# Scores of two heads as two half-depth products, in three self-attentions and a cross attention

**Profile.** The page is one execution under the profiler, slowest core; times in us unless marked ns, Lnnn a source line. Parts: engine busy times, 40 slices in busy tenths (PEclk is TensorE's granted clock), DMA queues, the critical chain, the costliest instruction groups (busy, mean ns, idle before and its releaser), DMA issues.

```text
span 978.5 us, 21520 instructions
## 1 busy us (share of the span) xinstructions
PE 899.2 (92%) x6712; PEld 736.2 (75%) x6712; DVE 619.8 (63%) x1689; ACT 527.7 (54%) x1526; POOL 239.6 (24%) x457
## 2 busy tenths in 40 slices
PE   5899978999999999999999979999799788888688
PEld 3677768888888888888888857877689466666565
DVE  4778756666666666666555268888553666766474
ACT  2577745555555555555555146776446286666241
POOL 3444320000000000000000143332147287776210
PEclk9999999999999999999999989999899899999996
DMA  7000000000000000000000200000312000000000
GB/s 278 1 1 0 0 1 1 2 1 2 0 0 0 0 0 0 0 0 0 0 0 0 77 35 1 0 0 0 108 28 53 25 2 0 0 0 0 22 1 22
DMA packets 9399, 16.15 MB, mean 17 GB/s; under 512 B 816, under 2 KB 5040, under 8 KB 8976
## 3 DMA queue, kind: packets, MB, share of 16 engines
q1 hardware_dynamic: 8400, 13.68, 4.1%
q0 software_dynamic: 960, 1.97, 0.9%
HBM read 13.61 MB, written 2.03 MB: 16 GB/s over the span
## 4 chain that ended last, share of the span: by engine, by line
PE 74%; ACT 8%; DVE 7%; issue 5%; POOL 2%; DMA 1%; ACTq 1%; DVEq 1%; POOLq 0%; SPq 0%
PE psum L681 9%; PE psum L693 9%; PE psum L549 9%; PE psum L661 5%; PE psum L663 5%; PE psum L662 4%; PE psum L653 4%; PE psum L569 4%; ACT arena L1048 4%; PE psum L646 3%; PE psum L587 3%; PE psum L621 2%; PE psum L762 1%; PE psum L840 1%; ACT arena L1051 1%
## 5 line engine op out<-in xcount | busy, mean ns | idle before, releaser
L1489 DVE TENSOR_REDUCE xnegmax<-psum 128x1 f32<-128x768 f32 x128 | 122.4, 956 | 138.5 <-PE psum L663 138.3
L1152 ACT ACTIVATE arena<-psum,xnegmax 128x768 f32<-128x768 f32 x128 | 115.5, 903 | 138.5 <-DVE xnegmax L1489 97.4
L549 PE MATMUL psum<-arena 128*128 (+2 forms) x768 | 186.0, 357 | 0.9 <-ACT arena L1051 0.2
L1836 POOL TENSOR_TENSOR arena<-arena,pack_a 128x256 f32 (+1 forms) x192 | 117.2, 613 | 136.4 <-PE psum L549 63.4
L1051 ACT ACTIVATE arena<-psum,arena 128x256 f32<-128x256 f32 (+1 forms) x256 | 112.3, 445 | 60.9 <-DVE arena L1359 27.7
L549 PEld LDWEIGHTS psum<-arena 128*128 128x128 f32 x768 | 121.7, 191 | 9.1 <-issue 2.8
L569 PE MATMUL psum<-pack_a,arena 128*128 128x128 f32 x704 | 109.1, 275 | 19.7 <-ACT arena L1058 13.8
L569 PEld LDWEIGHTS psum<-pack_a,arena 128*128 128x128 f32 x704 | 79.8, 141 | 39.7 <-ACT arena L1058 15.6
L681 PE MATMUL psum<-pack_a,arena 128*128 128x128 f32 x768 | 106.8, 275 | 0.2 <-ACT arena L1143 0.2
L661 PE MATMUL psum<-kv_high,xq_high 128*128 128x384 f32 x256 | 100.8, 394 | 3.3 <-DVE xq_low L1478 1.7
L1882 POOL COPY acur<-A_all 128x128 f32 (+1 forms) x18 | 5.2, 293 | 387.1 <-PE psum L646 387.1
(11 more groups left out here) (284 smaller groups left out, 1610.8 us busy)
## 6 DMA issues: line engine op xcount, KB each, us to landing
w1all<-in_w SPq DMA_DIRECT2D x1, 2048.0 KB, 9.8
arena<-in_w SPq DMA_DIRECT2D x1, 2048.0 KB, 9.3
pack_v<-in_pack_v SPq DMA_DIRECT2D x1, 1088.0 KB, 9.6
pack_l<-in_pack_l SPq DMA_DIRECT2D x1, 1079.5 KB, 12.7
pack_q<-in_pack_q SPq DMA_DIRECT2D x1, 1024.0 KB, 7.4
pack_f<-in_pack_f SPq DMA_DIRECT2D x1, 684.0 KB, 10.8
pack_a<-in_pack_a SPq DMA_DIRECT2D x1, 649.0 KB, 6.1
pack_b<-in_pack_b SPq DMA_DIRECT2D x1, 578.0 KB, 9.5
```

Of the source, the lines that this page charges most:

```text
L549: last = mm(bank[j][:, u * T:u * T + keys], qm[:, j, u * P:(u + 1) * P], kT[:, bass.ds(b * T, keys)], start=True, stop=not a.causal)
L1152: activation(xprob[:, u % 2, half * KEYS:(half + 1) * KEYS].rearrange("p (c w) -> p c w", c=2), src, ACT.Exp, bias=xnegmax[:, u % 2, half: ...
L1489: v.tensor_reduce(xnegmax[:, u % 2, half:half + 1], banks_pair(half), AX.XY, ALU.max, negate=True)\
L1836: pool.tensor_tensor(qm[:, j, :], qT[:, bass.ds(b * T, T)], headmask[:, bass.ds(g * HG + j, 1)].broadcast_to([P, T]), ALU.mult)\
```

**Starting point.**

- time, median of 3: 982.09 us (979.44 to 985.11)
- the profiled execution's own time: 980.29 us
- its span: 978.5 us
- PE (TensorE matmul) busy: 899.2 us, 92%
- DVE busy: 619.8 us, 63%
- ACT busy: 527.7 us, 54%
- POOL busy: 239.6 us, 24%
- granted TensorE clock, mean: 0.973
- chain that ended last: PE 74%, ACT 8%, DVE 7%

**Computes.**

```python
# first self-attention; the second has no causal mask, the third clips the scores to +-100 and adds floors
q, k, v = jnp.split(qkv, 3, axis=2)                       # 16 heads of 8
att = jnp.einsum('bhqd,bhkd->bhqk', q, k) * (1.0 / np.sqrt(HD))
att = jnp.where(causal[None, None], att, -jnp.inf)
att = jax.nn.softmax(att, axis=-1)
y = jnp.einsum('bhqk,bhkd->bhqd', att, v)
...
# cross attention: x is the context (512 tokens per batch), lat the latents (256 per batch), both normalised
q = lat @ Wq                                              # 16 heads of 64
kv_input = jnp.concatenate([x, lat], axis=1)              # 768 keys
k, v = jnp.split(kv_input @ Wkv, 2, axis=-1)
dots = jnp.einsum('bhid,bhjd->bhij', q, k) * scale
attn = jax.nn.softmax(dots, axis=-1)
out = jnp.einsum('bhij,bhjd->bhid', attn, v)
return out @ Wout                                         # after the heads are put together
```

**Modification.** In the cross attention, the plain keys and queries of a pair of heads are projected for each batch (`keys_queries`: 64 rows for one head, 64 for the other), and each score is one f32 product over 64 rows; two heads' products go to the two halves of the rows and to different banks. The split into high and low parts, the A matrices and their preparation are gone. A unit is now one tile of 128 queries for both heads. Two of the three evacuations of transposes are VectorE's, one is ScalarE's. In the self-attentions the features of q and k are reordered on the host, so that two heads of a pair lie in different halves of the rows; one GpSimd product masks the queries of both, and the two score products use 64 rows each. Their iterations go through the batches first and the head groups second.

```diff
# self-attention, TensorE
-                def scores(it, b, j, prev):
-                    pe.wait_ge(a.qm_ready, it * HG + j + 1)
+                def scores(it, b, pair, prev):
+                    pe.wait_ge(a.qm_ready, it * 2 + pair + 1)
...
-                        pe.wait_ge(a.exp_done, it * HG + j - 3)
+                        pe.wait_ge(a.exp_done, it * HG + 2 * pair - 2)
                     for u in range(2):
                         keys = P if a.causal and u == 0 else T
-                        last = mm(bank[j][:, u * T:u * T + keys], qm[:, j, u * P:(u + 1) * P],
-                                  kT[:, bass.ds(b * T, keys)], start=True, stop=not a.causal)
+                        for side in range(2):
+                            rows = slice(64 * side, 64 * (side + 1))
+                            last = mm(bank[2 * pair + side][:, u * T:u * T + keys], qm[rows, pair, u * P:(u + 1) * P],
+                                      kT[rows, b * T:b * T + keys], start=True, stop=not a.causal)
+                            if u and not a.causal:
+                                last.then_inc(a.score_psum, 1)
                         if a.causal:
                             mask = laterb if a.clip else causalb
-                            last = mm(bank[j][:, u * T + keys - P:u * T + keys], identb[:, :], mask[:, :],
-                                      start=False, stop=True)
-                    last.then_inc(a.score_psum, 1)
+                            for side in range(2):
+                                last = mm(bank[2 * pair + side][:, u * T + keys - P:u * T + keys], identb[:, :], mask[:, :],
+                                          start=False, stop=True)
+                                if u:
+                                    last.then_inc(a.score_psum, 1)
...
                     for j in range(HG):
-                        if cur:
-                            scores(it, b, j, prev)
+                        if cur and j % 2 == 0:
+                            scores(it, b, j // 2, prev)
# self-attention, GpSimd
-                    for j in range(HG):
+                    for pair in range(2):
...
-                        pool.tensor_tensor(qm[:, j, :], qT[:, bass.ds(b * T, T)],
-                                           headmask[:, bass.ds(g * HG + j, 1)].broadcast_to([P, T]), ALU.mult)\
+                        pool.tensor_tensor(qm[:, pair, :], qT[:, bass.ds(b * T, T)],
+                                           headmask[:, bass.ds(g * 2 + pair, 1)].broadcast_to([P, T]), ALU.mult)\
# cross attention, TensorE
-                def queries(it, u):
-                    mm(bank[6][:, T:2 * T], acur[:, u % 2, :], kvT[:, u // 2, S2:KEYS], start=True, stop=True)\
-                        .then_inc(sx["q_psum"], 1)
+                def keys_queries(it, b, half):
+                    pe.wait_ge(sx["acur_ready"], it + 1)
+                    if half == 0:
+                        last = mm(bank[7][:, :], acur[:, 0, :], kvT[:, b, 0:S2], start=True, stop=True)
+                    else:
+                        for k in range(2):
+                            last = mm(bank[7][:, k * T:(k + 1) * T], acur[:, k, :], kvT[:, b, S2:KEYS], start=True, stop=True)
+                    last.then_inc(sx["kq_psum"], 1)
...
-                def scores(u, half):
+                def scores(b, t):
                     for c in range(2):
-                        out, tile, keys = bank[2 * half + c][:, 0:W], slice(half * P, (half + 1) * P), slice(c * W, (c + 1) * W)
-                        mm(out, xq_high[:, u % 2, tile], kv_high[:, u // 2, keys], start=True, stop=False)
-                        mm(out, xq_high[:, u % 2, tile], kv_low[:, u // 2, keys], start=False, stop=False)
-                        last = mm(out, xq_low[:, u % 2, tile], kv_high[:, u // 2, keys], start=False, stop=True)
-                    last.then_inc(sx["score_psum"], 1)
+                        for a in range(2):
+                            rows = slice(XD * a, XD * (a + 1))
+                            last = mm(bank[2 * a + c][:, 0:W], xkq[rows, b % 2, KEYS + t * P:KEYS + (t + 1) * P],
+                                      xkq[rows, b % 2, c * W:(c + 1) * W], start=True, stop=True)
+                            if c:
+                                last.then_inc(sx["score_psum"], 1)
...
                         if cur:
-                            pe.wait_ge(sx["q_ready"], n + 1)
+                            pe.wait_ge(sx["kq_ready"], it * 8 + 2 * b + 2)
                             if prev or u:
-                                pe.wait_ge(sx["exp_done"], n * 2 - 1)
...
+                                pe.wait_ge(sx["exp_done"], n * 2)
+                            scores(b, odd)
                             pe.wait_ge(sx["v_ready"], n + 2)
+                            keys_queries(it + (b + 1) // 4, (b + 1) % 4, odd)
+                        if behind:
+                            transposed(n - 1, (u - 1) % 8, 0, first)
+                            transposed(n - 1, (u - 1) % 8, 1, first)
+                        if begin:
+                            weighted(it * 4 + b - 1, (b - 1) % 4, 0)
+                        if end:
+                            weighted(it * 4 + b - 2, (b - 2) % 4, 1)
+                            factors(it * 4 + b - 2)
+                        if behind:
+                            transposed(n - 1, (u - 1) % 8, 2)
+                        if cur:
+                            pe.wait_ge(sx["kq_ready"], n + 3)
                             values(it + (b + 1) // 4, (b + 1) % 4, odd)
```

More of the change, by code:

```diff
@@ L132, in decoder @@
         vx = kvx[:, NC * P:2 * NC * P].rearrange("p (t c) -> p t c", t=NC)
-        kv_high = sb("kv_high", [P, B, KEYS], f32r)
-        kv_low = sb("kv_low", [P, B, KEYS], f32r)
+        sb("over_moments", [P, 2 * B * KEYS])
         sb("behind_kv_low", [P, 2 * NC * D + 6 * 4 * D - 2 * B * KEYS])
@@ L611, in attention @@
                 pe.wait_ge(a.k_ready, 2)
[L612 to L615, removed]
+                body(1, 1, 1, prev2=False)
+                for b in range(2, B):
+                    body(b, b, b % 2)
+                with pe.Fori(1, G) as g:
+                    for b in range(B):
+                        body(g * B + b, b, b % 2)
                 def project(h):
@@ new lines, in transposed @@
+                def transposed(m, u, c, first=False):
+                    if c == 0:
+                        pe.wait_ge(sx["exp_done"], m * 2 + 2)
+                        if not first:
+                            pe.wait_ge(sx["pT_dve"], m * 2)
+                    if c == 1 and not first:
+                        pe.wait_ge(sx["pT_act"], m)
+                    if c == 2:
+                        pe.wait_ge(sx["pT_dve"], m * 2 + 1)
+                    for i in range(2):
+                        for a in range(2):
+                            kt = 2 * c + i
+                            last = transpose(bank[4 + (3 * u + c) % 2][:, (2 * i + a) * P:(2 * i + a + 1) * P],
+                                             xprob[:, u % 2, a * KEYS + kt * P:a * KEYS + (kt + 1) * P], ident)
+                    last.then_inc(sx["pT_psum"], 1)
@@ L692, in weighted @@
+                def weighted(p, b, half):
+                    if half == 0:
+                        pe.wait_ge(sx["pT_dve"], p * 4 + 4)
+                        pe.wait_ge(sx["pT_act"], p * 2 + 2)
+                        pe.wait_ge(sx["y_done"], p + 1)
+                    pT_of = xpT[:, b % 2, :, :].rearrange("p t (k a q) -> p t k a q", k=KT, a=2)
+                    for kt in range(3 * half, 3 * half + 3):
                         for a in range(2):
                             mm(bank[6][XD * a:XD * (a + 1), 0:T], xv[:, b, kt * P + XD * a:kt * P + XD * (a + 1)],
-                               xpT[:, b % 2, a, kt * T:(kt + 1) * T], start=(kt == 0), stop=(kt == KT - 1))
+                               pT_of[:, :, kt, a, :], start=(kt == 0), stop=(kt == KT - 1))
@@ L701, in factors @@
                     last.then_inc(sx["rb_psum"], 1)
[L703 to L708, removed]
+                keys_queries(0, 0, 0)
+                pe.wait_ge(sx["kq_ready"], 1)
+                keys_queries(0, 0, 1)
+                pe.wait_ge(sx["kq_ready"], 2)
+                values(0, 0, 0)
+                pe.wait_ge(sx["v_ready"], 1)
+                values(0, 0, 1)
                 def body(it, prev, cur):
@@ L712, in body @@
                         n, b, odd = it * 8 + u, u // 2, u % 2
-                        weigh = odd and (prev or u > 1)
                         behind = (prev and u == 0) or (cur and u)
+                        first = not prev and u == 1
+                        begin = odd and (prev or u > 1)
+                        end = not odd and (prev or u > 2)
                         if cur:
-                            pe.wait_ge(sx["q_ready"], n + 1)
-                            if prev or u:
```

(63 more changed lines are left out.)

173 lines of the change are left out of this document (50 added, 123 removed).

**Forecast.** TensorE was taken to bound the cross attention and second self-attention, but not the third. Gains of 12 us (cross), 16 (second), 9 (first) and 7 (third) sum to 44: 982 becomes 938 us, range 914 to 962.

**After the run.** Change in run time: +2.1%.

The changed kernel took 1001.38 us (median of 8, 999.58 to 1003.75) against 980.72 us (979.08 to 985.11) for the kernel before in the same runs: ratio 1.0208, 95% interval 1.0189 to 1.0227. It is about 20 us slower, where 44 us faster were forecast. The span went from 978.5 to 998.4 us.

What follows compares the result with a forecast made beforehand.

Steps and rivals of the forecast that it cites:

- Half-depth products side by side: Cross attention: eight 64-row f32 products of 384 columns overlap at about 0.58 of serial, about 3.1 us instead of 5.3.
- The way to the other side: Half-depth products hardly overlap at 384 columns, self-attentions give nothing: about 1035 us; slower was given 0.06.
- The net of the cross attention's loop: Each of 32 steps: scores save 1.1 us, key projection costs 0.88; net 0.1 to 0.3, some 6 us in all.
- The start of the cross attention: Ahead of the cross attention's loop: A products (2.06 us) and key splitting go, about 6 us gained.
- The self-attentions: 16 iterations each: second saves 1.4 us, given 1.0 because of VectorE, 16 us; first 0.55 us, 9 us.
- The third self-attention: TensorE isn't the bound there; fewer GpSimd products against coarser waits by pairs gain 7 us.

**Why the prediction was wrong.**

The prediction summed 44 us of gain: 12 in the cross attention, 16, 9 and 7 in the second, first and third self-attention. Measured were 1001.38 us against 980.72, a loss of 20.7 (ratio 1.0208, 1.0189 to 1.0227).

**The main cause.** The score products became cheaper as forecast, but the time did not hang on them. In the self-attentions a ring of waits between ScalarE, TensorE and VectorE, 6.49 us for an iteration of the second, took over where TensorE's 6.6 us of work had been the bound, and the cross attention paid its saving back for the keys and at each change from one kind of product to another (12.39 to 12.47 us for a step). So the gain stayed out. The loss came at the joints between the stages, where TensorE had less to do and was granted its low clock (1.2 instead of 2.4 GHz) for about 108 us in all instead of 53. About half of the loss is that clock: with 22 unused TensorE products put into the waits at the start of the cross attention and 31 into those of the last stages the changed kernel took 990.5 us instead of 1001.4, although it did more work, and the low clock was granted for some 77 us. The 10 us that were left of the loss lie in the cross attention with its two joints (438.5 to 443.4 us), the third self-attention (130.7 to 135.7 us, of it 17 us at the low clock), the last stages (68.6 to 70.6 us) and the first self-attention (101.5 to 102.7 us), less what the second gained (105.8 to 102.9 us).

**Half-depth products side by side: right.** Eight of 384 columns were put at 3.1 us for a pair of heads and a batch. Two groups of four took 1.49 us each, 3.0 together. The Trainium skill, on its page "TensorE: Matmul & The Clock Gate", Part 3 (packing small matmuls), says that products over different row groups run concurrently; this case's trace agrees, with 1.49 us for four products that would take about 2.6 one after the other (each 1.5 times the 0.44 us of 256 columns). The way to the other side that the prediction named, no overlap and about 1035 us, did not come about either.

**The net of the cross attention's loop: mis-sized by 0.2 to 0.4 us a step, which is its sign.** A gain of 0.1 to 0.3 us was forecast for each of 32 steps; a step went from 12.39 to 12.47 us. From the start of one group of products to the start of the next, over 20 steps, the scores fell from 4.74 to 2.98 us: they gave 1.8 us and not 1.1, since the 24 split products had cost 0.20 us each on average and not 0.18. The projection of keys and queries costs 1.93 us (0.97 and 0.96) where the two query products cost 0.78: 1.15 more and not 0.88. The rest was not in the sum at all. The values' projection, the transposes, the weighing of the values (now in two halves) and the spreading of the factors have the same number of products as before, and cost 0.2, 0.2, 0.15 and 0.13 us more, together 0.7 us. At the end one more unit hangs behind the last scores, 2.1 us, which the prediction did not price.

**The start of the cross attention: wrong in sign.** With the A products and the key splitting gone, 6 us of gain were put there; it became 5.1 us longer (24.4 to 29.5). The new start is a row of dependent steps, keys, ScalarE's copy, queries, copy, values, copy, scores, with TensorE waiting for each copy. TensorE was busy for 3.40 of 6 us from 140 us on, the clock fell to 0.50, and the products there took nearly twice as long: 2.04 us for the first key projection against 1.12 in the loop. With unused products in those waits the clock stayed at 1.00 and the start took 25.9 us, so 3.6 of the 5.1 us are the clock's. It fell as well with the self-attentions left as before (8.4 us of low clock, a start of 28.7 us), so the new start is enough for it; with the old start behind the changed self-attentions it fell too, but the start took 25.1 us only.

**The self-attentions: the failed step.** The prediction took the iteration as TensorE's busy time with VectorE's busy time as the floor: 6.7 us, minus 1.4, not under 5.4, so 1.0 us of gain. In the second self-attention TensorE did go idle (69.48 of 80 us busy instead of 79.86), but two iterations went from 13.23 us to 13.0 only. What holds them is not any engine's busy time but a ring of waits: the first maxima, the second head's exponentials, ScalarE's copy of that head's transposes, the fourth head's transposes, VectorE's copy and factors, the next first maxima, 6.49 us. In the kernel before, the same steps took an estimated 6.2 us, just under TensorE's 6.6, so they did not show as the bound but stood in its timeline. Two runs show that it is the ring. With full-depth products in the new order, which take 1.3 us more in each iteration, the loop grew by 0.35 us. With ScalarE's copy moved ahead of the second head's exponentials, and nothing else changed, it shrank by 0.44 us, to 12.1 for two, and the kernel took 989.5 us; 0.15 us of that may be VectorE's copy of the factors, which no longer ran beside a product of GpSimd (0.29 instead of 0.72 us). With the copy moved, the first and second self-attention were together 12 us faster than in the changed kernel (96.2 and 98.5 us instead of 102.6 and 104.1) and 12.6 us faster than before (101.5 and 105.8): about half of the 25 us forecast for them was there, behind one wait.

**The third self-attention: wrong in sign.** Fewer GpSimd products against coarser waits were put at a gain of 7 us, with no working behind the number; the stage became 5.3 us longer (130.7 to 136.0). GpSimd's busy time did fall (75.53 to 61.83 of 105 us), but it was no bound, and the price of the scores did not count either: with full-depth products its two iterations took 16.75 us, as with half-depth ones. Its loop went from 16.57 to 16.76 us for two iterations, about 1 us in all; the coarser waits and the new order are what is left to explain that, and they were not tried apart. The larger part lies at the two ends. The first four iterations took 26.2 us with the low clock in them instead of 24.6, and 25.0 with full-depth products, where the clock stayed up. From the start of the last iteration to the projection it took 17.8 us instead of 15.0, and 16.3 with the self-attentions' part of the change alone, where the clock stayed up in that stretch. So an estimated 2.7 of the 5.3 us go with the low clock here too (1.2 and 1.5).

**What the prediction did not have at all: the clock.** The sum held every product at the price of the full clock. It ought to have asked what a TensorE with gaps is granted. The Trainium skill, on the same page, Part 1 (the HAM clock gate), says that the chip sets the gate by how busy TensorE has been recently, and that activity releases it. The runs agree in two places: with filled waits the clock stayed at 1.00 at 140 to 152 us, and in the first 40 us of the last stages. At the very end they do not show it: with filled waits TensorE was busy for 26.99 of 30 us there, and the clock was still 0.57. The page's terms give the cost of low clock as the throttled time times one minus the ratio; by that the 55 us more would cost an estimated 28 us. The runs show less: filling the waits took 31 us of low clock away and 11 us of time. Where waits hold a loop the low clock costs next to nothing: in the third self-attention two iterations with a low stretch in them took 9.41 and 7.34 us, 16.75 together, as those without (8.21 and 8.55).

**What stays open.** Of the 5.7 us that the last stages lost, 4.6 lie in their last part (27.0 to 31.6 us), where the low clock was granted for 29.9 us instead of 19.1. They took 74 us, with 37 us of low clock, with the cross attention's part of the change alone, too, where the third self-attention ahead of them was the old one; with the self-attentions' part alone they took 70.8. Why the cross attention, some 350 us earlier, goes with this was not found. What the clock looks at was not separated either. Products of half depth are not needed for its fall ahead of the cross attention: with that attention's part of the change alone it fell at 144.1 us, before any such product (the first came at 152.6). But from 133.6 us to the fall at 142.5 us TensorE had nothing but transposes to do, and the filling put plain products between them; whether their kind or the filled time kept the clock up is open. In the kernel before, the clock stayed at 1.00 with TensorE busy for 4.37, 4.15 and 3.70 us of the three times 6 us from 134 us on. And moving ScalarE's copy was tried in the changed kernel only, not in the kernel before.

**What to carry to other kernels.**

Busy time says which engine is the bound now, not what comes next: before pricing a cheaper product, follow one iteration around, with each wait and each engine's order, and see how long the ring is that the product does not stand in. Here it was 6.49 us against the 6.6 that TensorE needed, and an estimated 6.2 in the kernel before, where the lines could be read ahead of the change: of the 1.0 us forecast an estimated 0.4 was there. And work taken from TensorE at a joint between stages can cost more than it gives, when what is left is a row of dependent steps; there, look at the granted clock of the stretch before and after, and keep the joint short or TensorE busy.

**What the runs showed that was not expected.**

Twenty-two products with unused results at the start of the cross attention made that start 3.6 us shorter (29.5 to 25.9 us). The fall of the clock ahead of it, at 142.5 us, came without a long gap: TensorE's waits there were at most 1.4 us each, with 4.17 of 6 us busy from 134 to 140 us, all of it transposes. VectorE's copy of the factors took 0.29 us where no product of GpSimd ran beside it and 0.61 to 0.75 us where one did. And a low clock inside a loop that waits hold cost next to nothing, while at a joint the products in the chain took 1.8 times as long (2.04 instead of 1.12 us, 2.82 instead of 1.56).
